# Four slots instead of two for the q and k rows of a head in the local attention of a two-block transformer kernel

## The diff under test

The first attention gets two more slots for q rows and two for k rows, laid into `scratch`, which the setup used for weights and which the later stages use again. Four heads are loaded at the start, and head h + 4 is loaded when the second pass of head h has read its slot. In the queue, the maxima rows of head h + 1 now come ahead of that load. GpSimd fills the constant rows of the new slots at the start of the stage. The loop over heads is unrolled by four instead of two. The semaphores of the four attention stages and of the redo stage are given back after each stage and cleared by the sync engine in the output projection that follows. In the functions left out below, `sem(...)` became `stage_sem(...)` and nothing else.

```diff
 
         def sem(name):
             return ctx.enter_context(nc.semaphore(name))
+
+        stage = ExitStack()
+        used = []
+
+        def stage_sem(name):
+            used.append(stage.enter_context(nc.semaphore(name)))
+            return used[-1]
 
 
         x_res = sb("x_res", [P, NT, C])
@@ -176,6 +183,8 @@
         unit_bad = w_qkv[:, 0, 2 * NQT:2 * NQT + UNITS]
         unit_bad2 = w_qkv[:, 0, 2 * NQT + UNITS:2 * NQT + 2 * UNITS]
         up_to = work[0:UNITS, 0:UNITS]
+        q_more = scratch[:, 0:TOK].bitcast(BF16).rearrange("p (s n) -> p s n", s=2)
+        k_more = scratch[:, TOK:2 * TOK].bitcast(BF16).rearrange("p (s n) -> p s n", s=2)
         marks = scratch[:, 2 * S_PAD:6 * S_PAD].bitcast(BF16).rearrange("p (s n) -> p s n", s=2 * QT)
         probs = work[:, :].rearrange("p (s n) -> p s n", s=PT_SLOTS)
         hidden = work[:, :].rearrange("p (s n) -> p s n", s=HB)
@@ -518,24 +527,33 @@
         def window_attention(pfx):
-            (loaded0, loaded1, v_ready, a_ready, step, parts_ok, mT_ok, mT_out, mrow_in, st_ok, p_ok, pv_ok, acc_out,
-             o_ps, o_read, o_step) = (sem(f"{pfx}_{n}") for n in (
-                 "loaded0", "loaded1", "v_ready", "a_ready", "step", "parts", "mT", "mT_out", "mrow_in", "st", "p", "pv", "acc_out",
+            (loaded0, loaded1, loaded2, loaded3, rows_ok, v_ready, a_ready, step, parts_ok, mT_ok, mT_out, mrow_in, st_ok, p_ok, pv_ok, acc_out,
+             o_ps, o_read, o_step) = (stage_sem(f"{pfx}_{n}") for n in (
+                 "loaded0", "loaded1", "loaded2", "loaded3", "rows", "v_ready", "a_ready", "step", "parts", "mT", "mT_out", "mrow_in", "st", "p", "pv", "acc_out",
                   "o_ps", "o_read", "o_step"))
-            loaded = [loaded0, loaded1]
+            loaded = [loaded0, loaded1, loaded2, loaded3]
+            q_at = [q_stack[:, 0, :], q_stack[:, 1, :], q_more[:, 0, :], q_more[:, 1, :]]
+            k_at = [k_stack[:, 0, :], k_stack[:, 1, :], k_more[:, 0, :], k_more[:, 1, :]]
+            SLOTS = 4
             NB = 4
 
 
             def heads(eng, emit):
 
 
-                emit(0, 0, 2)
-                emit(1, 1, 2)
-                with eng.Fori(1, H // 2 - 1) as i:
-                    emit(i * 2, 0, 2)
-                    emit(i * 2 + 1, 1, 2)
-                emit(H - 2, 0, 1)
-                emit(H - 1, 1, 0)
+                for z in range(SLOTS):
+                    emit(z, z, SLOTS)
+                with eng.Fori(1, H // SLOTS - 1) as i:
+                    for z in range(SLOTS):
+                        emit(i * SLOTS + z, z, SLOTS)
+                for z in range(SLOTS):
+                    emit(H - SLOTS + z, z, SLOTS - 1 - z)
+
+            def head_rows(sp, h, z):
+
+                rows = bass.ds(h * D, D)
+                sp.dma_start(q_at[z][0:STACK, :], q_dram[rows, :, :].rearrange("d s n -> (d s) n")).then_inc(loaded[z], 16)
+                sp.dma_start(k_at[z][0:STACK, :], k_dram[rows, :, :].rearrange("d s n -> (d s) n")).then_inc(loaded[z], 16)
 
             def is_first(h):
                 return isinstance(h, int) and h == 0
@@ -543,27 +561,38 @@
             with nc.Block() as block:
                 @block.sync
                 def _(sp):
-                    def max_rows(h, e):
+                    def max_rows(h, z):
                         sp.wait_ge(mT_out, h + 1)
                         for part in range(2):
-                            sp.dma_start(q_stack[MAX_ROW + part:MAX_ROW + part + 1, e, :].rearrange("o (t q) -> o t q", q=P),
+                            sp.dma_start(q_at[z][MAX_ROW + part:MAX_ROW + part + 1, :].rearrange("o (t q) -> o t q", q=P),
                                          max_T[part * NT:(part + 1) * NT, :]).then_inc(mrow_in, 16)
 
-                    load_stack(sp, 0, 0, TOK, loaded)
-                    load_stack(sp, 1, 1, TOK, loaded)
+                    head_rows(sp, 0, 0)
+                    head_rows(sp, 1, 1)
+                    head_rows(sp, 2, 2)
+                    head_rows(sp, 3, 3)
                     max_rows(0, 0)
 
-                    def emit(h, e, left):
-                        if left >= 2:
+                    def emit(h, z, left):
+                        if isinstance(h, int) and h == 1:
+                            sp.wait_ge(rows_ok, 2)
+                        if left >= 1:
+                            max_rows(h + 1, (z + 1) % SLOTS)
+                        if left >= SLOTS:
                             sp.wait_ge(st_ok, NB * (h + 1))
-                            load_stack(sp, h + 2, e, TOK, loaded)
-                        if left >= 1:
-                            max_rows(h + 1, 1 - e)
+                            head_rows(sp, h + SLOTS, z)
                     heads(sp, emit)
 
                 @block.gpsimd
                 def _(pool):
-                    def emit(h, e, left):
+                    nc.gpsimd.memset(q_more[MASK_ROW:P, :, :], 1.0).then_inc(rows_ok, 1)
+                    nc.gpsimd.memset(k_more[MASK_ROW:P, :, :], 1.0).then_inc(rows_ok, 1)
+                    pool.wait_ge(rows_ok, 2)
+                    nc.gpsimd.memset(k_more[MASK_ROW:MASK_ROW + 1, :, :], 0.0).then_inc(rows_ok, 1)
+                    pool.wait_ge(rows_ok, 3)
+
+                    def emit(h, z, left):
+                        e = z % 2
                         wait(pool, pv_ok, (h - 1) * NT)
                         nc.gpsimd.tensor_copy(v_head[:, e, :, 0:D + 1].unsqueeze(2), v_sb[:, :, bass.ds(h, 1), :]
                                               ).then_inc(v_ready, 1)
@@ -571,14 +600,16 @@
 
                 @block.tensor
                 def _(pe):
-                    def stage_a(h, e):
-
-                        pe.wait_ge(loaded[e], (h - e) * 16 + 32)
+                    def stage_a(h, z):
+
+                        pe.wait_ge(loaded[z], (h - z) * (32 // SLOTS) + 32)
+                        if isinstance(h, int) and h == 2:
+                            pe.wait_ge(rows_ok, 3)
                         wait(pe, step, 2 * h - 1)
                         for w in range(NT):
                             last = nc.tensor.matmul(ps[:, w // 4, (w % 4) * P:(w % 4 + 1) * P],
-                                                    q_stack[0:A_ROWS, e, w * P:(w + 1) * P],
-                                                    k_stack[0:A_ROWS, e, w * P:(w + 1) * P], start=True, stop=True)
+                                                    q_at[z][0:A_ROWS, w * P:(w + 1) * P],
+                                                    k_at[z][0:A_ROWS, w * P:(w + 1) * P], start=True, stop=True)
                         last.then_inc(a_ready, 1)
 
                     def transpose_max(h):
@@ -598,9 +629,10 @@
                     stage_a(0, 0)
                     transpose_max(0)
 
-                    def emit(h, e, left):
+                    def emit(h, z, left):
+                        e = z % 2
                         if left >= 1:
-                            stage_a(h + 1, 1 - e)
+                            stage_a(h + 1, (z + 1) % SLOTS)
                         if not is_first(h):
                             transpose_out(h - 1, 1 - e)
                         pe.wait_ge(mrow_in, 32 * (h + 1))
@@ -608,8 +640,8 @@
                             wait(pe, p_ok, h * NB + b - 1)
                             for w in range(4 * b, 4 * b + 4):
                                 last = nc.tensor.matmul(ps[:, 4 + b % 2, (w % 4) * P:(w % 4 + 1) * P],
-                                                        k_stack[0:B_ROWS, e, w * P:(w + 1) * P],
-                                                        q_stack[0:B_ROWS, e, w * P:(w + 1) * P], start=True, stop=True)
+                                                        k_at[z][0:B_ROWS, w * P:(w + 1) * P],
+                                                        q_at[z][0:B_ROWS, w * P:(w + 1) * P], start=True, stop=True)
                             last.then_inc(st_ok, 1)
                         pe.wait_ge(v_ready, h + 1)
                         wait(pe, acc_out, h)
@@ -1605,6 +1638,9 @@
             with nc.Block() as block:
                 @block.sync
                 def _(sp):
+                    for number in used:
+                        sp.sem_clear(number)
+                    used.clear()
                     prefetch(sp)
 
                 @block.tensor
...
         window_attention("win")
+        stage.close()
         out_project(0, w_o, "so", 0, nothing)
...
```

More of the change, by code:

```diff
@@ L697, in attention @@
             (loaded0, loaded1, v_ready, a_ready, a_read, m_step, parts_ok, mT_ok, mT_out, mrow_in, st_ok, p_ok, pv_ok, acc_out, o_ps, o_read,
-             o_step) = (sem(f"{pfx}_{n}") for n in (
+             o_step) = (stage_sem(f"{pfx}_{n}") for n in (
                  "loaded0", "loaded1", "v_ready", "a_ready", "a_read", "m_step", "parts", "mT", "mT_out", "mrow_in", "st", "p", "pv",
@@ L702, in attention @@
             if mask:
-                mask_in = sem(f"{pfx}_mask_in")
```

(5 more changed lines are left out.)

## The computation

```python
def _self_attn(h, w_qkv, b_qkv, w_so, b_so):          # C = 256, H = 16, D = 16, WIN = 128, SHIFT = 64
    qkv = h @ w_qkv + b_qkv
    qkv = jnp.roll(qkv, -SHIFT, axis=1)
    qkv = qkv.reshape(B, nw, WIN, 3, H, D)
    q, k, v = (qkv[:, :, :, 0], qkv[:, :, :, 1], qkv[:, :, :, 2])
    scores = jnp.einsum('bnqhd,bnkhd->bnhqk', q, k) / jnp.sqrt(jnp.float32(D)).astype(h.dtype)
    attn = jax.nn.softmax(scores, axis=-1)
    o = jnp.einsum('bnhqk,bnkhd->bnqhd', attn, v).reshape(B, L, C)
    o = jnp.roll(o, SHIFT, axis=1)
    return o @ w_so + b_so
```

## The kernel as it stood

| | us |
|---|---|
| median of 3 runs | 3899.22 (3893.92 to 3902.1) |
| profiled execution, its own time | 3892.69 |
| span of the profiled execution | 3891.2 |
| first score matmul of the first attention starts | 149.43 |
| last division of the first attention starts | 313.64 |
| `k_stack<-k_rows`, 384 KB, issue to landing, median of the first group of the page | 4.4 |
| mean granted TensorE clock over the whole span | 0.906 |

### One profiled run, no edit

The page is one execution under the profiler, slowest core; times in us unless marked ns, Lnnn a source line. Parts: engine busy times, 40 slices in busy tenths (PEclk is TensorE's granted clock), DMA queues, the critical chain, the costliest instruction groups (busy, mean ns, idle before and its releaser), DMA issues. The chain is left out here.

```text
span 3891.2 us, 68356 instructions
## 1 busy us (share of the span) xinstructions
PE 3272.1 (84%) x18661; PEld 1421.2 (37%) x18662; DVE 2802.1 (72%) x9321; ACT 2370.3 (61%) x3825; POOL 209.2 (5%) x691
## 2 busy tenths in 40 slices
PE   6667588887787788849779999999976999999979
PEld 5455233333333333335432322222233333333346
DVE  3435799899999899942268888888865777777731
ACT  1322588788888788821127777777753666666631
POOL 0001000000000000010000000000010000000011
PEclk8657799899999889979979999999987999999989
DMA  4522200000000000000140000000004000000000
GB/s 136 164 74 66 74 9 16 9 9 9 17 9 9 9 9 16 2 33 0 44 138 17 17 17 17 17 17 9 17 1 130 16 16 15 15 15 15 15 1 22
DMA packets 85065, 120.38 MB, mean 31 GB/s; under 512 B 13072, under 2 KB 70426, under 8 KB 84253
## 3 DMA queue, kind: packets, MB, share of 16 engines
q1 hardware_dynamic: 79613, 111.25, 9.4%
q10 hardware_dynamic: 5152, 5.71, 0.5%
HBM read 66.70 MB, written 49.69 MB: 30 GB/s over the span
## 5 line engine op out<-in xcount | busy, mean ns | idle before, releaser
L919 DVE TENSOR_REDUCE part_max<-ps 128x1 f32<-128x1024 f32 (+1 forms) x1024 | 1085.8, 1101 | 217.5 <-PE ps L788 208.6
L887 ACT ACTIVATE work<-ps 128x512 f32<-128x512 f32 (+1 forms) x1856 | 1046.8, 595 | 314.9 <-PE ps L804 268.5
L804 PE MATMUL ps<-q_stack,k_stack 99*128 99x512 bf16 (+1 forms) x1856 | 662.1, 388 | 45.6 <-ACT work L887 30.6
L788 PE MATMUL ps<-k_stack,q_stack 97*128 97x512 bf16 (+1 forms) x2048 | 559.6, 366 | 51.5 <-DMA k_stack<-k_rows 44.2
L1244 ACT ACTIVATE work<-ps 128x512 f32<-128x512 f32 (+1 forms) x832 | 465.5, 601 | 185.7 <-PE ps L1142 184.9
L817 PE MATMUL ps<-work,v_head 128*32 128x512 f32 (+1 forms) x3712 | 536.3, 608 | 0.0
L1139 PE MATMUL ps<-q_stack,k_stack 99*128 99x512 bf16 (+1 forms) x832 | 341.9, 411 | 136.9 <-ACT work L1244 120.1
L1304 DVE MAX8 cand<-hT 128x8 f32<-128x80 f32 (+1 forms) x2560 | 419.7, 227 | 33.8 <-ACT hT L1228 33.0
L1304 DVE MAX8 cand<-scratch 128x8 f32<-128x80 f32 (+1 forms) x2560 | 410.6, 227 | 43.6 <-ACT scratch L1228 34.9
L804 PEld LDWEIGHTS ps<-q_stack,k_stack 99*128 99x128 bf16 (+1 forms) x1856 | 154.7, 97 | 696.8 <-ACT work L887 602.1
L1118 PE MATMUL ps<-k_stack,q_stack 97*128 97x512 bf16 (+1 forms) x1024 | 240.7, 362 | 132.9 <-ACT scratch L1228 55.9
(11 more groups left out here) (181 smaller groups left out, 3234.7 us busy)
## 6 DMA issues: line engine op xcount, KB each, us to landing
q_stack<-q_rows SPq DMA_DIRECT2D x64, 384.0 KB, 3.7
q_rows<-work SPq DMA_DIRECT2D x32, 384.0 KB, 2.5
k_stack<-k_rows SPq DMA_DIRECT2D x32, 384.0 KB, 4.4
k_rows<-work SPq DMA_DIRECT2D x28, 384.0 KB, 2.5
k_stack<-k_rows SPq DMA_DIRECT2D x32, 300.2 KB, 4.1
q_rows<-work SPq DMA_DIRECT2D x32, 256.0 KB, 2.9
k_rows<-work SPq DMA_DIRECT2D x28, 256.0 KB, 2.9
q_stack<-max_T SPq DMA_DIRECT2D x384, 1.0 KB
```

The source lines that it names most:

```text
L788: last = nc.tensor.matmul(ps[:, bank + (k0 - lo) // 512, 0:w], q_stack[0:A_ROWS, e, q:q + P], k_stack[0:A_ROWS, e, k0:k0 + w], start=True, ...
L804: nc.tensor.matmul(out, k_stack[0:B_ROWS, e, u * P:u * P + w], q_stack[0:B_ROWS, e, c * QC:(c + 1) * QC], start=True, stop=True).then_inc( ...
L887: act.activation(probs[0:w, slot_of(e, c, u), :], ps[0:w, bank_of(e, c, u), :], ACT.Exp).then_inc(p_ok, 1)
L919: nc.vector.reduce_max(part_max[:, c % 2, a:a + 1], s, axis=AX.X).then_inc(a_read, 1)
```

## A guess before measuring

The prediction took the k-row loads to bound the first attention, with no engine full. Removing 41 us of waits, less 2 at the start, plus 1 for clock, saved 40 us: 3859 us expected, range 3847 to 3876.

## Measured

New time over old: 1.0038, so close to no change.

| | before | after |
|---|---|---|
| median, us (14 runs each) | 3896.58 (3884.97 to 3911.85) | 3909.22 (3903.76 to 3921.68) |
| ratio after to before | | 1.0038 (95% interval 1.0024 to 1.0052) |
| profiled execution, its own time | 3892.69 | 3907.19 |
| span | 3891.2 | 3905.5 |
| first score matmul of the first attention | 149.4 | 150.9 |

The kernel is slower by 0.38%, and the stage that was changed is faster by a third. The table shows where that turns over: the first attention ends 54.6 us earlier, 54.4 us of that are still there when the top-16 attention ends, and when the next stage begins the kernel is 9.9 us behind.

A forecast was written before the change was run, and what follows sets the result against it.

The forecast's parts named there:

- the sum: Whole kernel: 41 us of waits gone, minus 2 at the start, plus 1 for clock, giving 40 us saved.
- The strongest way to slower: First attention: maxima rows still land behind a 768 KB load, 10 us period stays, start loses 9 us: 3908 us; slower 0.02.
- What ends last is the load: First attention: next head's score matmuls wait for k rows, 2.96 us in each of heads 2 to 15, 41 us removable.
- A period of 7.28 us: First attention, per head: TensorE ends its value matmuls at 264.16 and starts the next head at once, from 256.88.
- now and then, for a few us more: First attention: TensorE at over 90% busy may be granted more clock, counted as 1 us gained.
- The maxima rows arrive by about 266.3: First attention: put ahead of the load, they land while TensorE has work until 267.1, so nearly all 41 us is kept.
- About 2 us: Start of first attention: head 0's maxima rows queue behind four heads' loads instead of two, an estimated 2 us lost.

## Review

### Why the prediction was wrong

Predicted were 3859 us (3847 to 3876) and a faster kernel with a chance of 0.94. Measured were 3909.22, slower by 0.38%.

- **The main cause.** In the timed runs one unit (one head, 512 queries) of the top-16 stage was sent through a slow repair, which the kernel before did not do. The stretch between the check of that stage and the next one took 88.2 us instead of 23.8, 64.4 us more, and ate the 54.4 us that the changed attention had gained; some 4 us more went in the stages behind it. The two profiled executions show this. The other times fit: all 14 of the changed kernel (3903.76 to 3921.68) lie over 40 us above its median without a repair (3859.22), and all 14 of the kernel before (3884.97 to 3911.85) lie near its time without one. With the unchanged program on another occasion and no repair, the time was 3859.22 us beside 3900.15 for the kernel before, ratio 0.9892 (0.9863 to 0.9920).
- **The step that failed** is a silent one: the sum (41 us of waits gone, 2 us lost at the start, 1 us for the clock) put the change of all other stages at nothing and gave no reason. No term, not even that for "slower", allowed for a stage whose work hangs on its data; the runs showed 64.4 us there. The strongest way to slower was a 768 KB load ahead of the maxima rows in each head; it did not happen.
- **What the repair hangs on.** Worked out in double precision from the reference, the 16th and 17th score of one row in head 9 lie 1.1e-7 apart at a value of 3.95, where neighbouring fp32 numbers are 2.4e-7 apart. A last rounding decides whether they are equal, and equal scores make the count of candidates that the stage checks 65 instead of 64. By the times of the trace the repaired unit lies between head 4 and head 14, near head 9 or 10 (an estimate). With the test widened so that a score up to 2.5e-6 below the 16th counts too, four units were repaired in the kernel after (4100.41 us) and four in the kernel before (4146.21 us), so the near ties are in the data of both. That this tie raised the flag in the timed runs is the best reading, and not shown: no run with a single repair was had again, and the check has other tests, none of which was excluded.
- **What has evidence against it.** Computed with four and with two slots in one kernel, the first attention gave no differing value in two executions, while a control with one altered value was seen. Giving back the semaphores, with two slots kept, brought no repair in one execution. None of these was made on the occasion of the timed runs, and on a later one the unchanged program had no repair either, so neither the new attention nor the semaphores are ruled out for the timed runs.
- **What stays open.** Why the flag rose in the timed runs of the kernel after, not in those of the kernel before that they were compared with, and not for the same program on a later occasion. Inputs that differ in their last bits from one occasion to another would explain the last, but not by themselves the second, if both attentions gave the same values there too. A value that depends on timing, such as one read before its last write has landed, or on the chip, would explain both and was not looked for.
- **"What ends last is the load": right.** The wait for k rows, 41.0 us in 14 heads, is gone.
- **"A period of 7.28 us", 41 us in all: too small a gain.** The stage ended 54.6 us earlier, with 6.46 us from head to head where it was 10.13. The missed term is the clock: "now and then, for a few us more" was put at 1 us, but the granted clock of the stage rose from 0.50 to 0.85, and the same 1,104 matmuls kept TensorE busy for 77.49 us instead of 111.37, 33.9 us less. The score matmuls of a head fell from 1.89 to 1.07 us. TensorE had stood idle for 3 us in each head before. The Trainium skill, page "TensorE: Matmul & The Clock Gate", section "HAM oscillation — how this bites in real kernels", describes a loop that waits for a transfer in each round and so starts each round at the lower clock; the trace before agrees, with a wait in each of 14 heads and 0.50 over the whole stage.
- **"The maxima rows arrive by about 266.3", behind TensorE's own work: half right.** They landed in 1.8 us, near the 1.6 assumed, instead of 3.2. With TensorE at the higher clock its own work no longer covered them, and they became the wait, 14.4 us in 12 of the heads.
- **The order of the queue was worth more than counted.** With four slots and the load still ahead of the maxima rows, the stage ended 31.0 us earlier than before, with the new order 54.6. The maxima rows landed in 3.1 us there and the clock of the stage was 0.69. The Trainium skill, page "DMA: Bandwidth & Descriptors", section "Queues, rings and completion order", says that descriptors are consumed in ring order on each DMA engine; 3.1 us behind a load and 1.8 us ahead of it agree.
- **"About 2 us" at the start: fair.** The second pass of head 0 began at 161.08 instead of 157.56, and 1.5 us of that was there at the stage's first matmul, so 2.0 us remain, 1.3 of them a longer wait for the maxima rows (2.79 against 1.45 us).
- **The time without the repair came near the forecast by luck.** 3859.22 us is the predicted 3859, but the first attention ended 50.6 us earlier in that kernel's trace, not 40, and the unchanged top-16 attention took 11.1 us longer than in the kernel before. Two variants whose only edit was in the count test, and which had no repair, took 3844.31 and 3839.33 us beside 3900.66 and 3900.15 before.

### What to carry to other kernels

Before summing up a change, look for stages whose work depends on values, such as repairs, retries and flags read into registers, and compare the instruction counts of the traces: the same program had 68,841 instructions with the repair and 68,315 without. An unchanged kernel's time can then jump by a whole repair from one occasion to another, here by some 64 us, so measure such a change again on another occasion or with the flag held still. Where a small latency-bound transfer shares a queue with a large one that nobody waits for, put the small one first.

### What the runs showed of the hardware

- The gain from taking away a 3 us wait per head was larger than the wait. The granted clock went from 0.50 to 0.91 in a stretch of 20 us, in which TensorE got through 240 matmuls instead of 137 with 15.84 us of busy time instead of 13.44. Over the whole stage the clock went from 0.50 to 0.85. In five executions of the four-slot stage it lay between 0.81 and 0.87.
- A pass of all engines over 16 unset flags costs 23.8 us; one repaired unit costs some 64 us more, of which VectorE's 16 searches and replacements over 1601 values take about 1.8 us each.
- The same program took 3909.22 us in one set of runs and 3859.22 us in another, with the kernel before at 3896.58 and 3900.15 beside them.
